# Linear attention with a gated feed-forward on eight cores: the old-state part of y moved from 32-row to 128-row tiles of TensorE, with the states widened by zeros on GpSimd

## The chip, the cores and the metric

The kernel runs on the 8 cores of one Trainium2 chip. Each core computes one of the 8 sequences of the batch by itself; nothing is exchanged between cores. The metric is the device time of one execution, in microseconds, of the slowest core. It is 137.56 us before the change (median of 3 runs, 137.38 to 137.63).

## The reference, cut to what matters

```python
x = L0_attn_x                                # (8, 512, 512): 8 sequences, 512 tokens, 512 features
xn = layernorm(x)
q, k, v = split(xn @ w_qkv.T, 3)             # 16 heads of 32
q, k = lrpe(q), lrpe(k)                      # [z*cos, z*sin]: a head's 32 features become 2 x 32
# chunks of 128 tokens, per head; s is the head's slope
scores = einsum('id,jd->ij', qi, ki) * exp(-s*(i-j)) * (i >= j)
o      = scores @ vi + (qi * exp(-s*(i+1))) @ state        # "new part" + "old-state part"
state  = exp(-s*128) * state + (ki * exp(-s*(127-j))).T @ vi
y = o of all heads;  s = y @ w_proj.T
g = silu(fp8(gelu(fp8(xn) @ fp8(wg0)) * (fp8(xn) @ fp8(wg1))) @ fp8(w_linear))     # 2048 hidden
out = x + s * g
```

## The kernel before

**Tiling.** The 16 heads are handled in 4 groups (`G = 4`) of 4 heads (`HG = 4`, `E = 32` features each), so a group fills 128 partitions. The 512 tokens are 4 chunks (`C = 4`) of 128 (`CH`). The 2048 hidden features of the feed-forward are 16 blocks (`HT`), each a step `ffn.n` with two products, gate and up. Everything of the attention is in float32 or in pairs of float16; a float32 product is carried out by TensorE in two passes, and each pass has its own record in the trace.

**Order.** Every engine walks through a list of steps written out by hand (the table `ORDER`). A step is a kind and a number: `y.2` is the y of head group 2. Engines meet only by semaphores, and each engine runs its list strictly in order. On TensorE the relevant stretch reads: `ffn.8 kv.1 score.1 ffn.9 y.0 ffn.10 k.3 kt.2 ffn.11 kv.2 score.2 ffn.12 y.1 ffn.13 q.3 kt.3 ffn.14 score.3 y.2 ffn.15 kv.3 most.0 y.3 most.1 ...`, and after it only the projection (`most`, `rest`) and the last linear layer (`lin`).

**One head group's life.** `kt.n` transposes k (line 754) and ScalarE copies it to `k_tok` (421). `kv.n` makes the chunks' increments of the state (776) in the PSUM bank `y_ps`. `state.n` on VectorE, lines 618 and 621, turns them into the running states in SBUF: `state[:, n % 2, c, part, :]`, where partition `h*32 + d` holds row `d` of head `h`'s state, 32 columns wide. `score.n` (764) makes the scores, `st.n` on VectorE (606) multiplies them with the decay mask. `qdec.n` makes `q_dec`, q times its decay (347 on GpSimd for groups 0 and 1, 595 on VectorE for groups 2 and 3). `y.n` (788 and 796) adds the two parts in `y_ps`, and ScalarE brings the result to `yT` (428).

**The y step.** The new part of a chunk is 4 products, one per head, with 128 rows (tokens) and 32 output columns: tiles of 128 x 32. The old-state part is 2 x 4 products, with 32 rows (the head's own features) and 32 output columns, at the tile positions on the array's diagonal: tiles of 32 x 32. The order within `y.n` is: new part of chunks 0 and 1, old part of 1 and 2, new part of 2 and 3, old part of 3. That makes 4 runs of products of one tile form.

**Waits around it.** `y.n` waits for `st.n`, `state.n` and `qdec.n`. `st.n` and `qdec.n` wait for `y.n-1` (they overwrite what it reads). `kt.n` waits for `st.n-1`, because both use the PSUM tensor `s_ps`. `kv.n` and `k.n` and `y.n` share the bank `y_ps`, so `kv.2` waits until `rotk.3` (line 577 on VectorE) has read what `k.3` left there, and `y.0` waits for `state.1`.

**VectorE between these steps.** It multiplies gate and up (`mul`, 627), converts and rounds them (`cast` 630, `act` 470), and scales and rounds the feed-forward's weights (`scale` 481, `round` 470). All of these read and write SBUF only. `st`, `state`, `rotk` and `rotq` have one input in PSUM.

**GpSimd** does 4 small steps of the layernorm at the start (`rstd`, lines 337 and 339, one element per partition), then `qdec.0` and `qdec.1`.

Of the kernel before, what the change touches and what calls it, by code (L numbers as in the profile page):

```python
# [32 lines left out]
P = 128  # L33
# [6 lines left out]
CH = 128  # L40
# [64 lines left out]
        rstd.0 rstd.1 rstd.2 rstd.3 qdec.0 qdec.1  # L105
# [24 lines left out]
def build(nc, x, w_qkv, w_proj, w_gating, w_linear, ident_th_d, decay_d, dec_d, out):  # L130
    ctx = ExitStack()
    with ctx:
# [3 lines left out]
        def sem(name):  # L136
# [10 lines left out]
        dec = sb("dec", [P, G * CH + HEADS + G], F32)  # L147
# [38 lines left out]
        kdec, bdec = dec[:, G * CH:G * CH + HEADS], dec[:, G * CH + HEADS:G * CH + HEADS + G]  # L186
        w_stage = [flat8[:, 0:KB * DIM], flat8[:, KB * DIM:2 * KB * DIM], yT[:, :, :].rearrange("p a b -> p (a b)")]
# [47 lines left out]
            sem("state_ready"), sem("y_ready"))  # L235

# [90 lines left out]
        def _(pool):  # L327
# [125 lines left out]
        def _(dve):  # L453
# [61 lines left out]
            for kind, n in steps("dve"):  # L515
# [65 lines left out]
                if kind == "v_dec":  # L581
                    if n == 0:
# [4 lines left out]
                        kdec[:, :].rearrange("p (h b) -> p h b", b=1).to_broadcast([P, HEADS, E]), ALU.mult).then_inc(vd_ready, 1)  # L587
                if kind == "qdec":
# [60 lines left out]
        def _(pe):  # L649
# [16 lines left out]
            for kind, n in steps("pe"):  # L666
# [112 lines left out]
                if kind == "y":  # L779
                    pe.wait_ge(st_ready, n + 1)  # L780
                    pe.wait_ge(state_ready, (C - 1) * (n + 1))
# [3 lines left out]
                    def new_part(c, first):  # L785
                        for h in range(HG):
                            rows = slice(h * E, (h + 1) * E)
                            ins = nc.tensor.matmul(y_ps[rows, c * CH:(c + 1) * CH], v_tok[:, c, n * P + h * E:n * P + (h + 1) * E],  # L788
                                                   st[:, h, c, :], start=first, stop=c == 0 or not first)
                        return ins  # L790

                    def old_part(c, first):
                        for part in range(2):
                            for h in range(HG):
                                rows = slice(h * E, (h + 1) * E)
# [3 lines left out]
                        return ins  # L799
# [39 lines left out]
def constants():  # L839
# [11 lines left out]
    return {"decay": decay, "dec": np.concatenate([qdec.reshape(P, G * CH), kdec, bdec], axis=1)}  # L851
# [28 lines left out]
```

## Time and profile before

| | |
|---|---|
| median of 3 runs (lowest, highest) | 137.56 us (137.38, 137.63) |
| the profiled execution's own time | 135.57 us |
| its span on the slowest core (core 2) | 133.8 us |
| spans of the 8 cores | 131.4, 133.2, 133.8, 131.6, 132.7, 132.6, 132.5, 133.2 us |
| granted TensorE clock, mean of each core | 0.993 to 1.000 |
| TensorE matmul busy | 125.2 us, 94% |
| VectorE busy | 96.1 us, 72% |
| ScalarE busy | 79.4 us, 59% |
| GpSimd busy | 9.1 us, 7% |

The span runs from the first to the last instruction of the core; the execution's own time contains in addition what lies around it, here 1.77 us. Matmuls are pipelined, so 94% busy says that TensorE rarely had nothing to do, not that it ran at its peak. In the rows of a timeline, "idle before" is the time in which that engine did nothing ahead of the row, and behind the arrow stands what ended it; "issue" means that it waited for nothing the profile shows.

### The profile page before, as it was taken

What the parts mean: (1) busy time and instruction counts of PE and PEld (TensorE: products, weight loads), DVE (VectorE), ACT (ScalarE), POOL (GpSimd) and SP (SyncE); (2) the same over time, 40 slices, a digit from 0 to 9 for tenths busy, and PEclk for the clock granted to TensorE, in tenths of its full rate; (3) what the DMA queues carried; (4) which work ended last, traced back from release to release, by engine and by line L of the source; (5) the groups of instructions that cost most, each with busy time, mean ns of one, the idle gap of its engine ahead of it and who ended that gap; (6) DMA issues with size and microseconds to landing.
All of it is one profiled execution on the core that took longest, in us unless ns stands there. A gap on an engine that the chain in (4) does not pass through costs nothing.

```text
span 133.8 us, 2983 instructions; the slowest of 8 cores (131.4 to 133.8 us)
## 1 busy us (share of the span) xinstructions
PE 125.2 (94%) x1212; PEld 66.2 (49%) x1212; DVE 96.1 (72%) x194; ACT 79.4 (59%) x127; POOL 9.1 (7%) x17
## 2 busy tenths in 40 slices
PE   6998989999999999999999949999999999999970
PEld 2366526454444445756664645557645444444420
DVE  0598999999999999999979893979393000255252
ACT  4599999999999976738577706636150200333300
POOL 2264000041000000000022000000000000000000
PEclk9999999999999999999999999999999999999998
DMA  3999999999998232744431457800000000022022
GB/s 83 238 334 386 398 244 163 331 413 332 331 318 290 32 137 69 250 162 157 143 110 65 156 143 205 256 37 5 5 0 5 0 0 0 0 78 78 0 78 78
DMA packets 6204, 20.44 MB, mean 153 GB/s; under 512 B 688, under 2 KB 816, under 8 KB 5936
## 3 DMA queue, kind: packets, MB, share of 16 engines
q1 hardware_dynamic: 6048, 20.20, 47.6%
q8 instruction: 9, 0.15, 0.5%
q10 hardware_dynamic: 144, 0.07, 0.2%
q14 instruction: 3, 0.02, 0.1%
HBM read 19.21 MB, written 1.05 MB: 151 GB/s over the span
## 4 chain that ended last, share of the span: by engine, by line
PE 65%; ACT 16%; DVE 9%; issue 3%; DMA 3%; DVEq 0%; ACTq 0%
PE s_ps L833 11%; PE s_ps L726 8%; PE gate_ps L741 8%; PE up_ps L741 7%; PE y_ps L714 6%; PE job_ps L821 5%; PE y_ps L796 5%; PE y_ps L788 3%; DMA ident_th<-in_ident_th 3%; PE s_ps L764 3%; PE up_ps L821 3%; PE gate_ps L821 3%; ACT wg L371 2%; PE s_ps L754 2%; PE job_ps L714 2%
## 5 line engine op out<-in xcount | busy, mean ns | idle before, releaser
L741 PE MATMUL gate_ps<-x,wg 128*128 128x512 fp8e4 (+1 forms) x68 | 16.7, 367 | 2.0 <-DVE wl L470 1.7
L741 PE MATMUL up_ps<-x,wg 128*128 128x512 fp8e4 x64 | 16.4, 379 | 0.0
L636 DVE SCALAR_TENSOR_TENSOR trig<-trig 128x512 bf16<-128x512 bf16 x4 | 2.8, 691 | 17.4 <-ACT trig L449 17.4
L833 PE MATMUL s_ps<-wpT,yT 128*128 128x512 f32 x32 | 14.4, 598 | 0.1
L440 ACT ACTIVATE act<-up_ps 128x512 bf16<-128x512 f32 x16 | 9.4, 585 | 6.2 <-PE up_ps L741 6.2
L440 ACT ACTIVATE gate<-gate_ps 128x512 bf16<-128x512 f32 x16 | 9.5, 592 | 6.0 <-PE gate_ps L741 5.5
L606 DVE TENSOR_TENSOR st<-s_ps,decay 128x2048 f32<-128x2048 f32 x4 | 9.2, 2289 | 2.7 <-PE y_ps L796 2.6
L407 ACT ACTIVATE gate<-gate 128x512 bf16<-128x512 bf16 x16 | 9.8, 626 | 0.3
L741 PEld LDWEIGHTS up_ps<-x,wg 128*128 128x128 f16 x64 | 6.3, 98 | 7.3
L741 PEld LDWEIGHTS gate_ps<-x,wg 128*128 128x128 f16 x68 | 5.9, 97 | 7.9 <-DVE wl L470 1.9
L833 PEld LDWEIGHTS s_ps<-wpT,yT 128*128 128x128 f32 x32 | 5.9, 190 | 6.8 <-issue 6.6
L446 ACT ACTIVATE trig<-job_ps 128x512 bf16<-128x512 f32 x2 | 1.2, 597 | 12.0 <-PE job_ps L821 12.0
L764 PE MATMUL s_ps<-q_rot,k_rot 32*128 32x128 f32 x256 | 8.3, 276 | 0.0
L627 DVE TENSOR_TENSOR act<-gate,act 128x512 bf16<-128x512 bf16 x16 | 6.4, 418 | 2.4 <-ACT act L440 2.2
L764 PEld LDWEIGHTS s_ps<-q_rot,k_rot 32*128 32x128 f32 x256 | 7.5, 186 | 0.9 <-issue 0.8
L371 ACT ACTIVATE wg<-ring 128x1024 f16<-128x1024 f32 x7 | 7.4, 1054 | 0.3 <-PE up_ps L741 0.3
L428 ACT ACTIVATE yT<-y_ps,old_back 128x512 f32<-128x512 f32 x3 | 2.1, 687 | 9.2 <-PE y_ps L796 9.2
L347 POOL TENSOR_TENSOR q_dec<-q_rot,dec 128x768 f32<-128x768 f32 x2 | 3.6, 1810 | 55.0 <-PE y_ps L796 38.8
L821 PE MATMUL job_ps<-wl,act 128*128 128x512 f16 x32 | 7.2, 379 | 0.0
L653 PE MATMUL gate_ps<-st 128*128 128x512 bf16 x14 | 5.9, 612 | 1.2 <-DVE st L458 1.2
L796 PE MATMUL y_ps<-q_dec,state 32*32 32x128 f32 x192 | 6.9, 272 | 0.0
L470 DVE TENSOR_SCALAR wg<-wg 128x1024 int16<-128x1024 int16 x16 | 6.5, 422 | 0.5
(109 smaller groups left out, 249.1 us busy)
## 6 DMA issues: line engine op xcount, KB each, us to landing
ring<-in_w_gating SPq DMA_DIRECT2D x16, 512.0 KB, 10.4
ring<-in_w_linear SPq DMA_DIRECT2D x8, 512.0 KB, 4.1
wl<-in_w_qkv SPq DMA_DIRECT2D x3, 512.0 KB, 9.2
xin<-in_x SPq DMA_DIRECT2D x4, 256.0 KB, 4.6
yT<-in_w_qkv SPq DMA_DIRECT2D x2, 512.0 KB, 18.1
decay<-in_decay SPq DMA_DIRECT2D x1, 1024.0 KB, 15.1
wpT<-in_w_proj SPq DMA_DIRECT2D x1, 1024.0 KB, 13.3
out<-xn SPq DMA_DIRECT2D x4, 256.0 KB, 2.0
```

The costliest lines, as they stand in the source:

```text
L371: nc.scalar.activation(piece_of(n), ring[:, slot, :], ACT.Copy, scale=F8).then_inc(act_scaled, 1)
L407: nc.scalar.activation(gate[:, n % GU_RING, :], gate[:, n % GU_RING, :], ACT.Gelu_apprx_tanh).then_inc(gelu_ready, 1)
L440: nc.scalar.activation(slot, ps[:, :], ACT.Copy, scale=1.0 / F8).then_inc(ready, 1)
L470: return nc.vector.tensor_scalar(bits, bits, RND16, RND16, ALU.add, ALU.subtract)
L606: nc.vector.tensor_tensor(st[:, :, :, :], s_ps[:, :, :].rearrange("p h (c i) -> p h c i", c=C), decay[:, n * HG:(n + 1) * HG, :].rearrange ...
L714: ins = nc.tensor.matmul(ps[:, toks], w[:, kb, :], xx[:, kb, toks], start=kb == 0 and m == 0, stop=kb == KB - 1 and m == len(parts) - 1)
L726: ins = nc.tensor.matmul(s_ps[:, n, :], xx[:, kb, toks], w[:, kb, cols], start=kb == 0 and m == 0, stop=kb == KB - 1 and m == 2)
L741: ins = nc.tensor.matmul(ps[:, c * CH:(c + size) * CH], wg8[:, n % W8_RING, i, kb, :], x8[:, c:c + size, kb, :], start=kb == 0, stop=kb == ...
L764: ins = nc.tensor.matmul(s_ps[:, h, toks], k_rot[rows, n, part, toks], q_rot[rows, n, part, toks], start=part == 0, stop=part == 1, tile_p ...
L796: ins = nc.tensor.matmul(y_ps[rows, c * CH:(c + 1) * CH], state[rows, n % 2, c - 1, part, :], q_dec[rows, part, c - 1, :], start=first and ...
L821: ins = nc.tensor.matmul(lin_ps[n][:, :], act8[:, k, n * P:(n + 1) * P], wl8[:, k, :], start=k == 0, stop=k == HT - 1)
L833: ins = nc.tensor.matmul(bank_part, yT[:, kb, n * P:(n + 1) * P], wpT[:, kb, cols], start=kb == 0, stop=kb == KB - 1)
```

## The change

The old-state part of y is computed in the tile form of the new part. For that, each state must have 128 rows: for head `h` the state block with the rows of the other three heads set to zero. A new step `pad.n` on GpSimd makes it: one product of `state` (repeated for 4 heads) with a new constant `own` (1 where the partition belongs to the head, else 0), 768 elements on each partition, into `wide[n]`. `wide[0]` lies in the upper half of `yT`, `wide[1..3]` in `k_rot[:, 0..2]`, which are free by then. The constant rides in the transfer of `dec` (4 more columns of 532).

`y.n` waits for `pad.n` (`wide_ready`) where it waited for `state.n`; `state.2` and `state.3` wait for `pad.0` and `pad.1` where they waited for `y.0` and `y.1`. Within `y.n` the order is now chunk by chunk: new part, then old part. GpSimd's list is `rstd.0 .. rstd.3 qdec.0 pad.0 pad.1 qdec.1 pad.2 pad.3`. The lists of the other engines are unchanged.

```diff
     "pool": """
-        rstd.0 rstd.1 rstd.2 rstd.3 qdec.0 qdec.1
+        rstd.0 rstd.1 rstd.2 rstd.3 qdec.0 pad.0 pad.1 qdec.1 pad.2 pad.3
     """,
...
+                if kind == "pad":
+                    pool.wait_ge(state_ready, (C - 1) * (n + 1))
+                    if n == 0:
+                        pool.wait_ge(small_in, 16)
+
+                        pool.wait_ge(wl_ready[V], G)
+                    else:
+
+                        pool.wait_ge(scores_done, n)
+                        pool.wait_ge(wide_ready, n)
+                    nc.gpsimd.tensor_tensor(
+                        wide[n], state[:, n % 2, :, :, :].rearrange("p c a e -> p (c a) e").rearrange("p n (h e) -> p n h e", h=1
+                                                                    ).to_broadcast([P, 2 * (C - 1), HG, E]),
+                        own.rearrange("p (n h e) -> p n h e", n=1, e=1).to_broadcast([P, 2 * (C - 1), HG, E]),
+                        ALU.mult).then_inc(wide_ready, 1)
...
                     if n >= 2:
 
-                        dve.wait_ge(y_done, n - 1)
+                        dve.wait_ge(wide_ready, n - 1)
...
                 if kind == "y":
                     pe.wait_ge(st_ready, n + 1)
-                    pe.wait_ge(state_ready, (C - 1) * (n + 1))
+                    pe.wait_ge(wide_ready, n + 1)
...
-                                ins = nc.tensor.matmul(y_ps[rows, c * CH:(c + 1) * CH], state[rows, n % 2, c - 1, part, :],
-                                                       q_dec[rows, part, c - 1, :], start=first and part == 0,
-                                                       stop=not first and part == 1, tile_position=(h * E, h * E))
...
-                    new_part(0, True)
-                    new_part(1, True)
-                    old_part(1, False)
-                    old_part(2, True)
-                    new_part(2, False)
-                    new_part(3, True)
-                    ins = old_part(3, False)
+                    for c in range(C):
                         for h in range(HG):
...
+                                                   st[:, h, c, :], start=True, stop=c == 0)
+                        if c >= 1:
+                            for part in range(2):
+                                for h in range(HG):
+                                    rows = slice(h * E, (h + 1) * E)
+                                    ins = nc.tensor.matmul(y_ps[rows, c * CH:(c + 1) * CH], wide[n][:, 2 * (c - 1) + part, h, :],
+                                                           q_dec[:, part, c - 1, :], start=False, stop=part == 1)
```

TensorE's instructions at `y.0` before (the two lines of `ffn.9` ahead of it, `ffn.10` behind it):

```order
L741 MATMUL up_ps<-x,wg 128x512 x3
L788 MATMUL y_ps<-st,v_tok 32x128 [waits qdec_ready,state_ready,st_ready]
L788 MATMUL y_ps<-st,v_tok 32x128 x7
L796 MATMUL y_ps<-q_dec,state 32x128 x16
L788 MATMUL y_ps<-st,v_tok 32x128 x8
L796 MATMUL y_ps<-q_dec,state 32x128 x8
L741 MATMUL gate_ps<-x,wg 128x512 [waits gate_bf,piece_ready]
```

and at `y.0` after; the old part's weights now lie in `yT` (that is `wide[0]`):

```order
L779 MATMUL up_ps<-x,wg 128x512 x3
L826 MATMUL y_ps<-st,v_tok 32x128 [waits qdec_ready,state_ready,wide_ready,st_ready]
L826 MATMUL y_ps<-st,v_tok 32x128 x7
L832 MATMUL y_ps<-q_dec,yT 32x128 x8
L826 MATMUL y_ps<-st,v_tok 32x128 x4
L832 MATMUL y_ps<-q_dec,yT 32x128 x8
L826 MATMUL y_ps<-st,v_tok 32x128 x4
L832 MATMUL y_ps<-q_dec,yT 32x128 x8
L779 MATMUL gate_ps<-x,wg 128x512 [waits gate_bf,piece_ready]
```

There are 40 products in both. The runs of one source follow each other in another order, and all 40 now have the tile form 128 x 32; the step has one more thing to wait for.

GpSimd's last instructions before (behind the layernorm):

```order
L339 TENSOR_TENSOR rstd<-var_eps,expo 128x1 [waits ln_var]
L347 TENSOR_TENSOR q_dec<-q_rot,dec 128x768 [waits q_ready,small_in]
L347 TENSOR_TENSOR q_dec<-q_rot,dec 128x768 [waits y_done,q_ready]
L132 UNCONDITIONAL_BRANCH
```

and after, where the outputs `yT` and `k_rot` are `wide[0]` and `wide[1..3]`:

```order
L346 TENSOR_TENSOR rstd<-var_eps,expo 128x1 [waits ln_var]
L370 TENSOR_TENSOR q_dec<-q_rot,dec 128x768 [waits q_ready,small_in]
L357 TENSOR_TENSOR yT<-state,dec 128x768 [waits wl_ready2,small_in,state_ready]
L357 TENSOR_TENSOR k_rot<-state,dec 128x768 [waits wide_ready,scores_done,state_ready]
L370 TENSOR_TENSOR q_dec<-q_rot,dec 128x768 [waits y_done,q_ready]
L357 TENSOR_TENSOR k_rot<-state,dec 128x768 [waits wide_ready,scores_done,state_ready] x2
L132 UNCONDITIONAL_BRANCH
```

Four instructions of the size of `qdec` are new on GpSimd, and `qdec.1` stands behind two of them.

## Rows read from the trace of the kernel before

**Rows 1.** The chain of waits (start, us, engine and output), the first half of y.0

```profile
66.51 0.57 PE y_ps L788 x16
67.08 1.00 PE y_ps L796 x32
```

**Rows 2.** Timeline, core 2, weight loads of y.0 (start, us, engine line op)

```profile
66.44 0.38 PEld L788 LDWEIGHTS y_ps<-st,v_tok 128*32 128x32 f32 x16 [0.42 <-issue]
...
68.59 0.37 PEld L796 LDWEIGHTS y_ps<-q_dec,state 32*32 32x32 f32 x16 [0.20 <-issue]
```

**Rows 3.** Timeline, core 1: GpSimd's qdec.0 and VectorE beside it

```profile
30.81 1.82 POOL L347 TENSOR_TENSOR q_dec<-q_rot,dec 128x768 f32<-128x768 f32 x1 [18.83 <-DMA dec<-in_dec]
32.35 0.29 DVE L542 SCALAR_TENSOR_TENSOR wpair<-wmax 128x1 f32<-128x1 f32 x1
```

**Rows 4.** Timeline, core 2: the same VectorE instruction, GpSimd idle

```profile
32.51 0.16 DVE L542 SCALAR_TENSOR_TENSOR wpair<-wmax 128x1 f32<-128x1 f32 x1
```

**Rows 5.** Timeline, core 0: GpSimd's rstd.3 beside scale.0 and round.0 of VectorE

```profile
11.05 0.69 DVE L481 TENSOR_SCALAR wg<-ring 128x1024 f16<-128x1024 f32 x1 [0.36 <-DMA ring<-in_w_gating]
11.08 1.16 POOL L339 TENSOR_TENSOR rstd<-var_eps,expo 128x1 f32<-128x1 f32 x1
11.78 0.43 DVE L470 TENSOR_SCALAR wg<-wg 128x1024 int16<-128x1024 int16 x1
```

**Rows 6.** Timeline, core 2: GpSimd's rstd.0

```profile
6.00 0.57 POOL L339 TENSOR_TENSOR rstd<-var_eps,expo 128x1 f32<-128x1 f32 x1
```

**Rows 7.** Timeline, core 2: VectorE from round.11 to state.1, shortened

```profile
60.68 0.42 DVE L470 TENSOR_SCALAR wg<-wg 128x1024 int16<-128x1024 int16 x1
...
61.34 0.29 DVE L470 TENSOR_SCALAR act<-act 128x512 int16<-128x512 int16 x1
...
65.58 0.60 DVE L621 SCALAR_TENSOR_TENSOR state<-state,dec,y_ps 128x64 f32<-128x64 f32 x2
```

**Rows 8.** Timeline, core 2: st.1, qdec.1, rotk.3 and kv.2

```profile
69.37 2.29 DVE L606 TENSOR_TENSOR st<-s_ps,decay 128x2048 f32<-128x2048 f32 x1 [0.47 <-PE y_ps L796]
69.41 1.81 POOL L347 TENSOR_TENSOR q_dec<-q_rot,dec 128x768 f32<-128x768 f32 x1 [38.85 <-PE y_ps L796]
74.17 1.22 DVE L577 SCALAR_TENSOR_TENSOR k_rot<-y_ps,trig 128x1024 f32<-128x1024 f32 x1
75.97 0.63 PE L776 MATMUL y_ps<-v_dec,k_tok 128*32 128x32 f32 x48
```

**Rows 9.** Timeline, core 2: ffn.12, the idle time before mul.12, qdec.2 and y.2

```profile
80.33 1.04 PE L741 MATMUL gate_ps<-x,wg 128*128 128x512 fp8e4 x4 [1.74 <-DVE wl L470]
83.24 0.43 DVE L627 TENSOR_TENSOR act<-gate,act 128x512 bf16<-128x512 bf16 x1 [2.25 <-ACT act L440]
92.03 0.95 DVE L595 TENSOR_TENSOR q_dec<-q_rot,dec 128x768 f32<-128x768 f32 x1
93.69 0.64 PE L788 MATMUL y_ps<-st,v_tok 128*32 128x128 f32 x16
```

**Rows 10.** Waits, core 2 (us in total, times, longest): VectorE before scale.15 and rotq.3

```profile
DVE q_rot L577 <- PE job_ps L714: 0.5, 1, 0.5
DVE wg L481 <- PE up_ps L741: 0.4, 1, 0.4
```

**Rows 11.** Timeline, core 0: ffn.12

```profile
78.06 1.04 PE L741 MATMUL gate_ps<-x,wg 128*128 128x512 fp8e4 x4
```

**Rows 12.** Timeline, core 2: st.3, state.3, qdec.3 and mul.15 ahead of y.3

```profile
96.61 2.29 DVE L606 TENSOR_TENSOR st<-s_ps,decay 128x2048 f32<-128x2048 f32 x1 [2.12 <-PE y_ps L796]
99.17 0.60 DVE L621 SCALAR_TENSOR_TENSOR state<-state,dec,y_ps 128x64 f32<-128x64 f32 x2
99.68 0.95 DVE L595 TENSOR_TENSOR q_dec<-q_rot,dec 128x768 f32<-128x768 f32 x1
100.55 0.42 DVE L627 TENSOR_TENSOR act<-gate,act 128x512 bf16<-128x512 bf16 x1
```

**Rows 13.** Timeline, core 2, weight loads: y.3

```profile
101.75 0.38 PEld L788 LDWEIGHTS y_ps<-st,v_tok 128*32 128x32 f32 x16 [0.76 <-issue]
```

More of the change, by code:

```diff
@@ L146, in build @@
         ident_th = sb("ident_th", [P, P + G], F32)
-        dec = sb("dec", [P, G * CH + HEADS + G], F32)
+        dec = sb("dec", [P, G * CH + HEADS + G + HG], F32)
         wmax = sb("wmax", [P, 3, 2], F32)
@@ L186, in build @@
         kdec, bdec = dec[:, G * CH:G * CH + HEADS], dec[:, G * CH + HEADS:G * CH + HEADS + G]
+        own = dec[:, G * CH + HEADS + G:G * CH + HEADS + G + HG]
+        wide_size = (C - 1) * 2 * HG * E
+        wide = [(yT[:, 2:4, :].rearrange("p g t -> p (g t)") if g == 0 else
+                 k_rot[:, g - 1, :, :].rearrange("p a t -> p (a t)"))[:, 0:wide_size].rearrange(
+                     "p (n h e) -> p n h e", n=2 * (C - 1), h=HG) for g in range(G)]
         w_stage = [flat8[:, 0:KB * DIM], flat8[:, KB * DIM:2 * KB * DIM], yT[:, :, :].rearrange("p a b -> p (a b)")]
@@ L235, in build @@
             sem("state_ready"), sem("y_ready"))
+        wide_ready = sem("wide_ready")
         gate_done, up_done, gate_bf, up_bf, gelu_ready, act_bf, act_f16, act_ready = (
@@ L587, in _ @@
                         kdec[:, :].rearrange("p (h b) -> p h b", b=1).to_broadcast([P, HEADS, E]), ALU.mult).then_inc(vd_ready, 1)
+                if kind == "pad":
+                    dve.wait_ge(state_ready, (C - 1) * (n + 1))
+                    if n == 0:
+                        dve.wait_ge(small_in, 16)
+                        dve.wait_ge(wl_ready[V], G)
+                    else:
+                        dve.wait_ge(scores_done, n)
+                        dve.wait_ge(wide_ready, n)
+                    nc.vector.tensor_tensor(
+                        wide[n], state[:, n % 2, :, :, :].rearrange("p c a e -> p (c a) e").rearrange("p n (h e) -> p n h e", h=1
+                                                                    ).to_broadcast([P, 2 * (C - 1), HG, E]),
+                        own.rearrange("p (n h e) -> p n h e", n=1, e=1).to_broadcast([P, 2 * (C - 1), HG, E]),
+                        ALU.mult).then_inc(wide_ready, 1)
                 if kind == "qdec":
@@ L780, in _ @@
                     pe.wait_ge(st_ready, n + 1)
-                    pe.wait_ge(state_ready, (C - 1) * (n + 1))
+                    pe.wait_ge(wide_ready, n + 1)
                     pe.wait_ge(qdec_ready, n + 1)
                     wait_y_bank(kind, n)
-                    def new_part(c, first):
+                    for c in range(C):
                         for h in range(HG):
@@ L788, in new_part @@
                             ins = nc.tensor.matmul(y_ps[rows, c * CH:(c + 1) * CH], v_tok[:, c, n * P + h * E:n * P + (h + 1) * E],
[L789 to L795, printed above, removed]
-                                ins = nc.tensor.matmul(y_ps[rows, c * CH:(c + 1) * CH], state[rows, n % 2, c - 1, part, :],
-                                                       q_dec[rows, part, c - 1, :], start=first and part == 0,
-                                                       stop=not first and part == 1, tile_position=(h * E, h * E))
-                        return ins
-                    new_part(0, True)
-                    new_part(1, True)
-                    old_part(1, False)
-                    old_part(2, True)
-                    new_part(2, False)
-                    new_part(3, True)
-                    ins = old_part(3, False)
+                                                   st[:, h, c, :], start=True, stop=c == 0)
[5 more added lines that the diff above has]
+                                                           q_dec[:, part, c - 1, :], start=False, stop=part == 1)
                     ins.then_inc(y_done, 1)
@@ L850, in constants @@
     bdec = np.exp(-sg * CH).astype(np.float32)
-    return {"decay": decay, "dec": np.concatenate([qdec.reshape(P, G * CH), kdec, bdec], axis=1)}
+    own = (head[:, None] == np.arange(HG)[None, :]).astype(np.float32)
+    return {"decay": decay, "dec": np.concatenate([qdec.reshape(P, G * CH), kdec, bdec, own], axis=1)}
 def laid_out(L0_attn_w_qkv, L0_attn_w_proj, L0_attn_theta, L0_ffn_w_gating, L0_ffn_w_linear):
```

## The prediction
> **What bounds the kernel now.** I read first the spans of the cores (131.4 to 133.8 us, clock at full speed on all), then the page's busy shares: TensorE 94%, VectorE 72%, GpSimd 7%. TensorE carries the chain of waits through nearly all of the second half, so what shortens TensorE's work there shortens the kernel, as long as nobody else becomes late. The chain inside y.0 [rows 1] shows its four runs: three of 16 records take 0.57 us each, the one of 32 records takes 1.00 (two of the four stand there, the other two repeat the 0.57). The weight loads of the same stretch [rows 2] show why a run has a fixed part: ahead of each change of the tile form the loader sits idle, 0.20 us with nothing to wait for but "issue". Then I looked at who gates y: on VectorE, the rows between the states are packed without a pause for 4 us [rows 7], so VectorE is the second chain, only just hidden: state.1 ends at 65.58 + 0.60 = 66.18, y.0 starts at 66.44 [rows 2, 7]. Last I looked for places where GpSimd and VectorE work at the same time, since that is what the change multiplies [rows 3 to 6].
>
> **The change part by part**
>
> *The tiles on TensorE (a gain).* 16 more records in a run cost 1.00 - 0.57 = 0.43 to 0.44 us, so a run is 0.13 us fixed plus 0.44 per 16 records. Both forms of 16 records take the same: their loads 0.38 and 0.37 us [rows 2], so widening from 32 to 128 rows costs nothing per product. Before: 3 x 0.57 + 1.01 = 2.72 us for 80 records. After: one run of 80, 0.13 + 5 x 0.44 = 2.33. That is 0.39 less for each y, 1.56 for the four.
>
> The Trainium skill has a rule that speaks against it (TensorE: Matmul & The Clock Gate, Part 3, "What overlaps and what doesn't"): a weight load overlaps running matmuls only where its row group differs, which the diagonal 32 x 32 tiles have and full-height column tiles don't. By that rule every load of the widened part would stand alone. The trace disagrees: the new part's full-height tiles load at the same pace. The sum is unchanged by it.
>
> *GpSimd and VectorE together (the main cost).* Each pad is a product of 768 elements from SBUF, the size of qdec on GpSimd: 1.81 us [rows 8]; the bounds are VectorE's 0.95 for the same size [rows 9] and twice 1.81, I take 1.81. What it does to VectorE: on core 1, qdec.0 runs on GpSimd until 32.63; an instruction of VectorE with two inputs in SBUF that starts at 32.35 ends at 32.64 after 0.29 us, where it takes 0.16 on core 2 with GpSimd idle [rows 3, 4]. It ended when GpSimd ended. The other way round, GpSimd's one-element rstd, 0.57 us undisturbed [rows 6], took 1.16 on core 0 beside two VectorE conversions and ended at 12.24, right behind the second (12.21) [rows 5]. But qdec.1 beside st.1, whose big input is in PSUM, has its plain 1.81 and leaves st.1 at 2.29 [rows 8]. So the two seem to exclude each other whenever VectorE works from SBUF with two inputs or in its fast conversions, which is nearly all of its work beside the pads.
>
> The Trainium skill says it outright (SBUF — State Buffer, "Who interferes with whom"): VectorE's second port pair is shared with GpSimd as an exclusive lock, held for the whole instruction, whoever comes first. The rows above agree in both directions, though the only instruction of VectorE that they show held is a tiny one.
>
> I take it that GpSimd, once between two VectorE instructions, holds VectorE for 1.81. Bounds: 0 (they don't disturb each other) and 1.81 for each.
>
> *pad.0.* It can start at about 60.8, behind state.0, while round.11 runs until 61.10; in the next gap it gets in and holds act.3 (61.34) until about 63.1, +1.75 [rows 7]. VectorE has no pause up to state.1, so this ends at 67.9 and y.0, which waits for state.1 (one bank) anyway, starts at 68.0 in place of 66.44. It ends at 70.33 in place of 69.16.
>
> *pad.1 and qdec.1.* pad.1 starts behind state.1 and holds the mul/cast/act/scale work behind it: 1.81 more. qdec.1 used to run beside st.1 at no cost; now VectorE is late, qdec.1 comes (after y.0) into that same SBUF work and holds it again: 1.81. VectorE's pause of 0.47 is used up. st.1: 69.37 + 1.75 + 1.81 + 1.81 - 0.47 = 74.3, to 76.6. kt.2 waits for it, to 76.7. rotk.3: 74.17 + 4.9 = 79.1, to 80.3. kv.2 waits for that: 80.4 in place of 75.97, +4.4 [rows 8].
>
> *pad.2, and what is given back.* TensorE idles 1.74 before ffn.12 on core 2 and not at all on core 0, which reaches it at 78.06 in place of 80.33 [rows 9, 11]; the releaser named there does not fit what ffn.12 waits for, and I leave its cause open. A wait that differs by core and has nothing to do with y may be covered by the new ones. VectorE idles 2.25 before mul.12. By TensorE alone y.2 would then be late by 4.4 - 1.74 - 0.39 (y.1) = 2.3. By VectorE: its work ended at 83.24 - 2.25 = 81.0, now 81.0 + 4.5 (the 4.9 of st.1 less 0.4 that it idles before scale.15) + 1.81 = 87.3, so mul.12 is late by 4.1; less 0.5 that it idles before rotq.3, and less 0.7 that lie between the end of qdec.2 (92.98) and y.2 (93.69) [rows 9, 10], y.2 is late by 3.0 (rounded up from 2.9). The later of the two counts: +3.0.
>
> *pad.3.* Counted from the start of st.3, state.3 ends at 99.77 - 96.61 = 3.16, and y.3 started at 101.75 - 96.61 = 5.14 [rows 12, 13], bound by most.0. Alone, pad.3 would end at 3.2 + 1.81 = 5.0: just hidden. But qdec.3 runs from 3.07 to 4.02, has two SBUF inputs, and mul.15 starts at 3.94, before it ends; so pad.3 runs from 4.36 to 6.2. y.3 starts 1.0 later. (If pad.3 got in at 4.02, 0.7; if it had to let all of mul, cast and act pass, 1.7.)
>
> *The other edits.* The earlier release of state.2 and state.3 and the four more columns of dec are worth nothing: state.2 waits for kv.2, kv.3 is later still, and dec landed before anybody used `own`. No DMA moves.
>
> *The sum,* against the profiled execution: y.2 starts +3.0 (the gains of y.0 and y.1 are in it), its own gain -0.39, y.3 +1.0, its gain -0.39: +3.2. Behind y.3 TensorE works without a wait to the end. Span 133.8 to 137.0; the execution's own time 135.57 to 138.8. The median of the runs is 2.0 above that execution; on it the sum gives 140.8 us. What would be too little for this measurement to tell from no change is 0.2%, 0.3 us.
>
> **The rivals**
>
> *Nobody holds anybody: faster.* TensorE's 1.56 comes out whole, pad.0 to pad.2 lie in spare time (pad.0 would end at 62.7, y.0 starts at 66.44), and pad.3 is just hidden, which decides from the moment that it ends over 0.1 us later. 137.56 - 1.56 + 0.1 = 136.1. For it: 1.81 and 2.29 unchanged side by side [rows 8], and only a tiny instruction seen held. Against it: rows 3 to 5.
>
> *GpSimd gives way.* VectorE keeps its pace and the pads stretch, as rstd.3 did [rows 5]. pad.0 has 66.44 - 60.8 - 1.81 = 3.8 us to spare, pad.1 and pad.2 more. pad.3 would wait for VectorE's work to run out, y.3 +1.7: 137.56 - 1.56 + 1.7 = 137.7, from 137.1 to 138.3. For it: rows 5. Against it: VectorE's dependent instructions leave gaps of 0.04 us (11.74 to 11.78 in rows 5) in which a waiting GpSimd can get in, and rows 3 show that it then keeps what it has.
>
> *Longer holds.* pads above 1.81 (both inputs are repeated patterns), or the 1.74 not given back: +4.7 to +6, 142.3 to 143.6.
>
> **How the numbers follow.** The forecast (holds, 139.3 to 142.3 as its own range: one hold less, or 1.5 more) 0.62; no disturbance 0.15; GpSimd gives way 0.18; longer holds 0.05. Faster by over 0.2%: 0.15 + 0.03 = 0.18. Within: 0.06, from the middle case. Slower: 0.62 + 0.05 + 0.09 = 0.76. The range that leaves 2 in 10 out reaches from 136.8, above the case without disturbance, to 142.8.
>
> **What would show it.** In the changed kernel's profile: y.0 as one run of about 2.3 us without idle 0.20 in it (the tiles); conversions of VectorE of about 2 us beside the pads in place of 0.29 to 0.43 (the holds), or in their place pads of 3 us or more (GpSimd gives way), or neither; y.0 at 68 and kv.2 at about 80 on core 2; st.1 later than qdec.1; y.3 waiting for GpSimd, about 6.1 us behind the start of st.3. I would be wrong if VectorE's busy time stays at 96 us.

## The result

The changed kernel takes 137.94 us in the median of 22 runs (136.44 to 153.66). The kernel before, run beside it 22 times, takes 137.47. Both medians contain runs in which one die ran at a lower clock; over the runs without that the ratio is **1.0139, interval 1.0112 to 1.0166**, some 1.9 us slower. The forecast was 140.8, range 136.8 to 142.8: the direction came as forecast and the time lies in the range, but the loss is 1.9 us where the sum said 3.2. By the time alone the forecast's mechanism is not confirmed: 137.94 lies below the 139.3 to 142.3 that the prediction gave its own case, and inside the 137.1 to 138.3 of its rival "GpSimd gives way". What tells the two apart is in the traces.

The profiled execution took 137.80 us; before it was 135.57.

| | before | after |
|---|---|---|
| span on the slowest core (core 2 in both) | 133.8 us | 136.0 us |
| VectorE busy | 96.1 us, 72% | 102.1 us, 75% |
| GpSimd busy | 9.1 us, 7% | 16.3 us, 12% |
| TensorE busy | 125.2 us, 94% | 124.3 us, 91% |

The page of after, busy time and share by engine:

```profile
PE 124.3 (91%) x1212; PEld 66.9 (49%) x1212; DVE 102.1 (75%) x194; ACT 79.4 (58%) x127; POOL 16.3 (12%) x21
```

Of the 2.2 us between the two spans, 0.8 lie ahead of st.0, where no pad has run yet. VectorE executes the same 194 instructions and is busy 6.0 us longer. GpSimd has four more instructions, 7.2 us. The groups by line and shape tell where VectorE's 6.0 us are; first after, then before (busy us, mean ns of one):

```profile
L665 DVE TENSOR_TENSOR act<-gate,act 128x512 bf16<-128x512 bf16 x16 | 10.3, 656 | 0.9 <-ACT act L463 0.9
L493 DVE TENSOR_SCALAR wg<-wg 128x1024 int16<-128x1024 int16 x16 | 8.1, 522 | 0.3
L668 DVE TENSOR_SCALAR act<-act 128x512 f16<-128x512 bf16 x16 | 5.7, 368 | 0.2
```

```profile
L627 DVE TENSOR_TENSOR act<-gate,act 128x512 bf16<-128x512 bf16 x16 | 6.4, 418 | 2.4 <-ACT act L440 2.2
L470 DVE TENSOR_SCALAR wg<-wg 128x1024 int16<-128x1024 int16 x16 | 6.5, 422 | 0.5
L630 DVE TENSOR_SCALAR act<-act 128x512 f16<-128x512 bf16 x16 | 4.5, 289 | 0.2
```

The same instructions, 16 each: +3.9, +1.6 and +1.2 us, 6.7 together (the 6.0 count overlapping instructions once). That is no slowdown of all of them but of five single ones, the same five on all eight cores. In what follows, a "hold" is such an instruction of VectorE that starts beside one of GpSimd and ends only behind it. The timeline of after, core 2, shows each beside the GpSimd instruction (all of it is 0.8 us later than in before: st.0 starts at 57.90 in place of 57.11):

```profile
61.64 1.58 POOL L357 TENSOR_TENSOR yT<-state,dec 128x768 f32<-128x768 f32 x1 [30.11 <-DVE state L659]
61.81 1.55 DVE L668 TENSOR_SCALAR act<-act 128x512 f16<-128x512 bf16 x1
...
68.16 2.02 DVE L665 TENSOR_TENSOR act<-gate,act 128x512 bf16<-128x512 bf16 x2
68.32 1.58 POOL L357 TENSOR_TENSOR k_rot<-state,dec 128x768 f32<-128x768 f32 x1 [5.10 <-DVE state L659]
...
70.94 2.31 POOL L370 TENSOR_TENSOR q_dec<-q_rot,dec 128x768 f32<-128x768 f32 x1 [1.05 <-PE y_ps L832]
71.51 2.03 DVE L493 TENSOR_SCALAR wg<-wg 128x1024 int16<-128x1024 int16 x1
73.46 2.28 DVE L644 TENSOR_TENSOR st<-s_ps,decay 128x2048 f32<-128x2048 f32 x1
...
80.98 1.58 POOL L357 TENSOR_TENSOR k_rot<-state,dec 128x768 f32<-128x768 f32 x1 [7.72 <-DVE state L659]
81.15 1.69 DVE L665 TENSOR_TENSOR act<-gate,act 128x512 bf16<-128x512 bf16 x1
...
102.11 0.95 DVE L633 TENSOR_TENSOR q_dec<-q_rot,dec 128x768 f32<-128x768 f32 x1
102.27 2.11 POOL L357 TENSOR_TENSOR k_rot<-state,dec 128x768 f32<-128x768 f32 x1 [19.71 <-DVE state L659]
102.98 1.69 DVE L665 TENSOR_TENSOR act<-gate,act 128x512 bf16<-128x512 bf16 x1
```

Read the ends. cast.3 (61.81) ends at 63.36, pad.0 at 63.22; the conversion's own time is 0.29. The multiply at 81.15 ends at 82.84, pad.2 at 82.56, own time 0.42. (The row at 68.16 is two multiplies, and the second is the one beside pad.1.) So VectorE starts its instruction a little behind GpSimd's, stands, and comes to an end 0.1 to 0.3 us behind it: +1.27 for each of the four pads. The fifth is round.13 at 71.51, held to the end of qdec.1 (73.25) and past it: +1.6. In before, qdec.1 had begun together with st.1 and held nobody [rows 8]; now st.1 starts at 73.46, 0.2 us behind qdec.1's end. GpSimd is held as well: pad.3 starts at 102.27 and has 2.11 in place of 1.58 with VectorE's qdec.3 running until 103.06; qdec.1 has 2.31 in place of 1.81, with a weight conversion of VectorE running ahead of round.13.

The matmuls of y.0, after, core 2, and then the product behind y.0 in before, core 2:

```profile
68.39 0.64 PE L826 MATMUL y_ps<-st,v_tok 128*32 128x128 f32 x16 [1.09 <-DVE state L659]
68.82 0.65 PE L832 MATMUL y_ps<-q_dec,yT 128*32 128x128 f32 x16
...
70.71 1.04 PE L779 MATMUL gate_ps<-x,wg 128*128 128x512 fp8e4 x4
```

```profile
69.16 1.04 PE L741 MATMUL gate_ps<-x,wg 128*128 128x512 fp8e4 x4
```

One run without idle time inside, from its first product at 68.39 to `ffn.10` at 70.71: 2.32 us with the change of form behind it, where the prediction put 2.33. Before it was 2.72, from 66.44 [rows 2] to 69.16.

To see where the program loses time I set each stage against the start of st.0 of its own core, on the cores that show no idle time of TensorE ahead of ffn.12 (its cause is looked for further down):

| us behind st.0's start | y.0 | st.1 | kv.2 | ffn.12 | y.2 | y.3 | end of span |
|---|---|---|---|---|---|---|---|
| before, cores 0 and 3 | 9.33 | 12.26 | 18.85 | 21.41 | 34.77 | 42.83 | 74.75 |
| after, cores 3 and 7 | 10.49 | 15.56 | 21.38 | 23.93 | 36.88 | 44.85 | 76.39 |
| difference | +1.16 | +3.30 | +2.53 | +2.52 | +2.11 | +2.02 | +1.64 |
| forecast of the difference | +1.55 | +4.9 | +4.4 | | +3.0 | +3.6 | +3.2 |

### The profile page after: what moved, and what is told of

Same layout as the page of the kernel before. It is cut to its first block, busy times and chain, and to the rows that moved or that the text cites. A ratio compares the mean times of both kernels' runs of the same rounds, so it can differ in the third digit from the quotient of the medians.

```text
span 136.0 us, 2991 instructions; the slowest of 8 cores (133.0 to 136.0 us)
## 1 busy us (share of the span) xinstructions
PE 124.3 (91%) x1212; PEld 66.9 (49%) x1212; DVE 102.1 (75%) x194; ACT 79.4 (58%) x127; POOL 16.3 (12%) x21
## 4 chain that ended last, share of the span: by engine, by line
PE 53%; DVE 19%; ACT 16%; issue 6%; DMA 4%; DVEq 0%; ACTq 0%
PE s_ps L859 10%; PE s_ps L764 8%; PE job_ps L847 5%; PE gate_ps L779 5%; PE up_ps L779 4%; PE y_ps L752 4%; DMA ident_th<-in_ident_th 4%; DVE act L665 3%; PE s_ps L802 3%; DVE st L644 3%; PE y_ps L832 3%; PE up_ps L847 3%; PE gate_ps L847 3%; DVE wg L493 2%; PE y_ps L826 2%
## 5 line engine op out<-in xcount | busy, mean ns | idle before, releaser
L665 DVE TENSOR_TENSOR act<-gate,act 128x512 bf16<-128x512 bf16 x16 | 10.3, 656 | 0.9 <-ACT act L463 0.9
L357 POOL TENSOR_TENSOR k_rot<-state,dec 128x768 f32<-128x768 f32 x3 | 5.3, 1757 | 32.5 <-DVE state L659 32.5
L493 DVE TENSOR_SCALAR wg<-wg 128x1024 int16<-128x1024 int16 x16 | 8.1, 522 | 0.3
L826 PE MATMUL y_ps<-st,v_tok 128*32 128x128 f32 x128 | 5.9, 275 | 1.3 <-DVE state L659 1.1
```

The costliest lines, as they stand in the source:

```text
L493: return nc.vector.tensor_scalar(bits, bits, RND16, RND16, ALU.add, ALU.subtract)
L665: nc.vector.tensor_tensor(up, gate[:, n % GU_RING, :], up, ALU.mult).then_inc(act_bf, 1)
```

## The experiments

**Which half of the change costs.** The tiles alone and the products alone:

```diff
 # e1_tiles: GpSimd as before; y's weights are the free buffers as they are, not the states
-        rstd.0 rstd.1 rstd.2 rstd.3 qdec.0 pad.0 pad.1 qdec.1 pad.2 pad.3
+        rstd.0 rstd.1 rstd.2 rstd.3 qdec.0 qdec.1
-                    pe.wait_ge(wide_ready, n + 1)
+                    pe.wait_ge(state_ready, (C - 1) * (n + 1))
 # e2_pads: the changed kernel, but y written as in the kernel before (32-row tiles)
```

> The old-state part in 128x32 tiles as after the change, but the four pads are left out (the weights of the old part are whatever lies there, so y is not the reference's) and y waits for its state as before. My theory (TensorE's gain is real, the loss comes from GpSimd holding VectorE): 4 x 0.39 = 1.56 us faster than before, ratio 0.989 (0.986 to 0.992), VectorE busy back at 96 us, y.0 on time. Rival (the wide tiles themselves cost, or their gain is swallowed by waits elsewhere, such as the idle time before ffn.12): ratio 0.997 to 1.01.

> The four pads on GpSimd as after the change, but y computed in the old 32x32 tiles from the plain states; nobody on TensorE waits for a pad. My theory (holds): VectorE's instructions beside the pads and beside qdec.1 last 1.27 and 1.6 us longer, VectorE busy 102 us, y.0 late by about 1.5, kv.2 by about 3: 2.5 to 4 us slower than before, ratio 1.018 to 1.03. Rival (the loss of the changed kernel comes from TensorE's new waits for the pads): ratio 1.000 to 1.004.

Measured: e1_tiles 136.56 us, ratio 0.9972 (0.9926 to 1.0018); e2_pads 139.19 us, 1.0170 (1.0087 to 1.0252). The products alone make the kernel slower, by a little less than the 1.018 to 1.03 expected, with an interval that reaches into it; the rival, TensorE's new waits for the pads, is out, since e2_pads has none of them. The tiles alone missed their expectation in time: 0.9972 is the rival's value, and the interval leaves out the 0.986 to 0.992 expected. The stages show the gain where no wait takes it back. On core 1, which nothing disturbs, y.0 to ffn.10 takes 2.33, and the span from st.0 ends at 73.23 in place of 74.75: 1.5 of the 1.56 us. Over all cores the median is 74.7 against 75.8, and core 7, the slowest, ends at 77.5: TensorE idles 2.5 us there until 89.3, for st.2, which came late behind a weight transfer that VectorE had waited for. Timeline of e1_tiles, core 1:

```profile
66.72 0.64 PE L826 MATMUL y_ps<-st,v_tok 128*32 128x128 f32 x16
67.19 0.62 PE L832 MATMUL y_ps<-q_dec,yT 128*32 128x128 f32 x16
...
68.50 0.62 PE L832 MATMUL y_ps<-q_dec,yT 128*32 128x128 f32 x16
69.05 1.04 PE L779 MATMUL gate_ps<-x,wg 128*128 128x512 fp8e4 x4
```

On six of its eight cores e2_pads has st.1 at 15.56, as the changed kernel has: with the holds it is VectorE that sets st.1, so y.0's faster tile is worth nothing there, and three tiles are left, 1.17. The undisturbed sum is +2.53 at kv.2, +0.31 for TensorE's wait for pad.3 (which e2_pads doesn't have: its y.3 starts 5.14 behind st.3, after's 5.45), and -1.17: +1.67, for the +1.64 of the table. The medians over the cores, 75.8 for before, 78.5 for e2_pads and 77.4 for after, agree with it within 0.3 us; the idle times ahead of ffn.12 are in them.

**Where else the product can be made.**

```diff
 # e3_act: four scaled copies per product on ScalarE, at pad.n in its list
+                    for h in range(HG):
+                        ins = nc.scalar.activation(wide[n][:, :, h, :], state[:, n % 2, :, :, :].rearrange("p c a e -> p (c a) e"),
+                                                   ACT.Copy, scale=own[:, h:h + 1])
 # e4_dve: the same product on VectorE, at pad.n in its list
-        scale.11 state.0 round.11
+        scale.11 state.0 round.11 pad.0
-        scale.103 round.103 mul.12
+        scale.103 round.103 pad.1 mul.12
```

> The changed kernel with the pads on ScalarE: four scaled copies of 192 elements per pad, one per head, put where ScalarE idled (behind up.8, up.11, up.13 and gelu.15). My theory: ScalarE does not hold VectorE, a pad is 4 x 0.36 = 1.45 us there; VectorE busy 96 us, y.0 on time, y.3 late by at most 0.3; the tiles' gain comes out: ratio 0.988 to 0.994. Rival (widening costs wherever it is done, by latency or by ScalarE's own queue): ratio 0.998 to 1.01.

> The changed kernel with the pads on VectorE itself: one product of 0.95 us each, pad.0 behind round.11, pad.1 behind round.103, pad.2 ahead of rotq.3, pad.3 ahead of qdec.3. My theory: VectorE gets 3.8 us more of its own work (busy 100 us) but no holds; on the path only pad.0 (0.7 at y.0, half of it absorbed before st.1) and perhaps 0.3 at pad.2: ratio 0.990 to 0.998. Rival (a microsecond of VectorE costs the same whether it works or is held): ratio 1.000 to 1.01.

Measured: e3_act 136.66 us, ratio 0.9924 (0.9858 to 0.9989), as expected, and the first version that beats both kernels. ScalarE's four copies take 1.48 us and hold nobody; VectorE is back at 96.0 us. (On core 6 one instruction is still held, round.13, by qdec.1; more on it below.) Timeline of e3_act, core 1:

```profile
63.02 1.48 ACT L447 ACTIVATE yT<-state,dec 128x192 f32<-128x192 f32 x4
```

e4_dve: 137.32 us, ratio 1.0115 (1.002 to 1.0209), where 0.990 to 0.998 was expected: a miss. The product has 0.95 us there, as assumed, and y.0 starts 0.76 later; but on six of eight cores y.1 starts at the same 25.2 us behind st.0, whatever time ffn.12 had. I had put pad.1 behind round.103, which VectorE reaches late, so y.1 waits for its weights until 82.0. That this wait is all of the miss is not shown. Timeline of e4_dve, core 2:

```profile
79.59 1.04 PE L779 MATMUL gate_ps<-x,wg 128*128 128x512 fp8e4 x4 [0.86 <-DVE wl L493]
...
81.05 0.95 DVE L621 TENSOR_TENSOR k_rot<-state,dec 128x768 f32<-128x768 f32 x1
...
82.11 0.64 PE L826 MATMUL y_ps<-st,v_tok 128*32 128x128 f32 x16 [0.61 <-issue]
```

**What a hold is.** Half of each product, and a fill in its place:

```diff
 # g1_half: heads 0 and 1 alone, 384 elements
-                        wide[n], ...to_broadcast([P, 2 * (C - 1), HG, E]),
+                        wide[n][:, :, 0:2, :], ...to_broadcast([P, 2 * (C - 1), 2, E]),
 # g4_memset: 768 elements, nothing read
+                    nc.gpsimd.memset(wide[n], 0.0).then_inc(wide_ready, 1)
```

> The changed kernel with each of GpSimd's four masked products cut to heads 0 and 1, 384 elements per partition in place of 768; heads 2 and 3 of the widened states are not written, so the old-state part of y is wrong there. Theory (a VectorE instruction under a GpSimd product stands until that product ends, whatever its length): the products take 0.8 to 1.0 us in place of 1.58, and VectorE's multiply or conversion under each takes 0.5 to 0.7 us more than its own time in place of 1.27. Rival (the hold is a piece of its own, of about 1.3 us, once per product): VectorE's instructions under the products still take 1.2 to 1.3 us more and end well after the product. First-half y then begins at 9.7 to 9.9 us behind the start of the first states in place of 10.49, and the last span shortens by about 1 us.

> The changed kernel with each masked product replaced by a GpSimd fill of the same 768 elements with zeros, which reads nothing; the old-state part of y is therefore zero. Theory (what holds VectorE is GpSimd's use of the memory port, reading or writing): the fill, of some 0.5 to 1.3 us, holds the conversion cast.3 and the multiplies mul.7 and mul.11 as the product did, each until the fill's end. Rival one (only the conversions, the fast one-input form, are held): cast.3 is 0.3 to 1 us longer and the multiplies keep 0.42 us. Rival two (it is GpSimd's two-operand form that holds): all of them keep their own 0.29 and 0.42 us.

Each ran once: g1_half 136.93 us, g4_memset 137.69, where the kernel before had a median of 138.76 in the same session. g1_half: the products take 0.94 us and cast.3 takes 0.92 (+0.63); y.0 starts at 9.86, as expected. With the first two holds half as long, round.13 starts ahead of qdec.1 again, the fifth hold is gone, and st.1 starts at 12.68 in place of 15.56. The length of the hold follows that of the product, as the theory has it, less 0.3 us: 1.27 for 1.58, 0.63 for 0.94. Timeline of g1_half, core 2:

```profile
60.83 0.94 POOL L357 TENSOR_TENSOR yT<-state,dec 128x384 f32<-128x384 f32 x1 [30.42 <-DVE state L659]
61.00 0.92 DVE L668 TENSOR_SCALAR act<-act 128x512 f16<-128x512 bf16 x1
```

g4_memset tells the kinds apart. Timeline of g4_memset, core 2:

```profile
62.43 0.95 POOL L357 MEMSET yT<- 128x768 f32 x1 [28.17 <-DVE state L655]
62.62 0.91 DVE L664 TENSOR_SCALAR act<-act 128x512 f16<-128x512 bf16 x1
...
68.32 0.76 DVE L661 TENSOR_TENSOR act<-gate,act 128x512 bf16<-128x512 bf16 x2
68.46 0.74 POOL L357 MEMSET k_rot<- 128x768 f32 x1 [5.08 <-DVE state L655]
...
79.37 0.95 POOL L357 MEMSET k_rot<- 128x768 f32 x1 [6.45 <-DVE state L655]
79.57 0.42 DVE L661 TENSOR_TENSOR act<-gate,act 128x512 bf16<-128x512 bf16 x1
80.02 0.45 DVE L664 TENSOR_SCALAR act<-act 128x512 f16<-128x512 bf16 x1
```

The conversion under the fill is held to its end (0.91 in place of 0.29; the one at 80.02 only for the fill's last 0.3 us: 0.45). The multiplies, two inputs, run through at their own 0.42 beside the fill, where the masked product held them for 1.27. So for a GpSimd instruction that reads nothing my theory (everything is held) failed, and rival one of the expectation came. The Trainium skill (SBUF — State Buffer, "Who interferes with whom") puts it so: VectorE's fast one-input conversions take the port pair shared with GpSimd against any GpSimd instruction; a VectorE instruction with two SBUF inputs contends only with GpSimd's reads. The trace agrees with both halves.

**The idle time before ffn.12.** The prediction left the cause of TensorE's idle time ahead of ffn.12 open, and it makes the cores differ. It stands at the same place of the program on 6 of 8 cores in before and in after. Timelines of before and of after, core 2:

```profile
76.53 2.07 PE L764 MATMUL s_ps<-q_rot,k_rot 32*128 32x128 f32 x64
80.33 1.04 PE L741 MATMUL gate_ps<-x,wg 128*128 128x512 fp8e4 x4 [1.74 <-DVE wl L470]
```

```profile
79.83 2.07 PE L802 MATMUL s_ps<-q_rot,k_rot 32*128 32x128 f32 x64
83.56 1.04 PE L779 MATMUL gate_ps<-x,wg 128*128 128x512 fp8e4 x4 [1.67 <-issue]
```

In after the profile names nobody who would have released it ("issue"). The profile also records transfers of instructions (in one queue nine of 16 KB on each core), and one of them fits. The table has it beside the moment at which TensorE goes on with ffn.12, and the time from the start of the last product ahead of it to that moment (0.2 us where there is no stop):

| | transfer | TensorE goes on | start to start |
|---|---|---|---|
| before, core 2 | 77.3 to 79.08 | 80.33 | 2.0 |
| before, core 1 | 77.1 to 78.67 | 79.80 | 1.5 |
| before, cores 0 and 3 | 72.8 to 73.8 | no stop | none |
| after, core 2 | 81.2 to 82.19 | 83.56 | 1.9 |
| after, core 6 | 79.2 to 80.71 | 81.98 | 1.4 |
| after, cores 3 and 7 | 76.7 to 77.7 | no stop | none |

On all twelve cores with the stop TensorE goes on 1.1 to 1.4 us after the transfer has landed. To test it, the same work with more instructions ahead of it: the warm-up matmuls at the start cut into pieces. (The expectations speak of 28 matmuls; it is 14, so 42 more matmuls with a weight load each, 84 instructions; 156 where the second group is cut as well.)

```diff
             for i in range(WARM_UP):
-                nc.tensor.matmul(gate_ps[:, :], warm[:, 0:P], warm, start=True, stop=True)
+                for j in range(4):
+                    nc.tensor.matmul(gate_ps[:, j * CH:(j + 1) * CH], warm[:, 0:P], warm[:, j * CH:(j + 1) * CH], start=True, stop=True)
```

> The products written on ScalarE (four scaled copies each), as in the faster version, and TensorE's first 28 warm-up matmuls cut into four of 128 columns each: the same work, 84 more instructions ahead of everything. Theory (the idle before the first gate matmul of unit 12 is TensorE waiting for its next 16 KB of instructions, which a transfer brings at 77 to 79 us): the point where it stands lies 84 instructions earlier in the program, within the first-half outputs or the second states, and no core has it at unit 12; the gap lies 84 matmuls or loads before the record where it was, in other words at the same record count. Rival (it waits there for VectorE or ScalarE): the gap stays in front of unit 12's gate, at a record count higher by 84 to 168. Time within 1 us of 136.6 in either case.

> As the run with 84 more instructions, with the second group of warm-up matmuls cut as well, 156 more in all. Theory (instructions arriving late): the standing point lies 156 instructions earlier, in the second states or before them, at the same record count as before, 0 to 2.5 us long by core. Rival: the gap stays in front of unit 12's gate. Time within 1 us of 136.6 by either; if the point comes to lie where TensorE runs 512-column matmuls, up to 1.5 us less on the slowest core.

> The kernel before with TensorE's first 28 warm-up matmuls cut into four of 128 columns each: the same work and arithmetic, 84 more instructions ahead, nothing else. Theory (the idle before unit 12's gate is TensorE waiting for its next instructions): it is gone on all 8 cores, that gate starts at 21.4 us behind the start of the first states on every core, as it does on the two cores of the kernel before that had no gap, and the time is 1 to 1.5 us under before, ratio 0.989 to 0.994. Rival (it waits there for VectorE's product or plane): the gap stays, 1.1 to 2.0 us on six cores, ratio 1.00.

| | us | ratio to before | interval | cores with the stop before ffn.12 |
|---|---|---|---|---|
| e3_act | 136.66 | 0.9924 | 0.9858 to 0.9989 | 7 of 8 |
| f1_shift84 (e3_act + 84) | 135.00 | 0.9713 | 0.9650 to 0.9776 | 0 of 8 |
| f2_shift156 (e3_act + 156) | 135.89 | 0.9738 | 0.9642 to 0.9834 | 0 of 8 |
| h1_before84 (before + 84) | 135.65 | 0.9869 | 0.9805 to 0.9934 | 0 of 8 |

The stop is gone on every core of the three lower ones, in the kernel before too, where ffn.12 now starts at 21.41 to 21.42 on all eight. Timeline of h1_before84, core 2:

```profile
76.91 2.07 PE L765 MATMUL s_ps<-q_rot,k_rot 32*128 32x128 f32 x64
78.91 1.04 PE L742 MATMUL gate_ps<-x,wg 128*128 128x512 fp8e4 x4
```

There are ten transfers now: one comes at 67.6 to 69.8, and the next one at 76.6 to 79.2. On core 2 of h1_before84 that one is under way (77.83 to 79.41) when TensorE goes on at 78.91 without a stop, so a transfer as such stops nobody; it seems to matter only when TensorE needs what it brings. The rival, a wait for VectorE or ScalarE, can't explain it: neither has a different instruction or order. Half of my expectation failed: I had said that the stop would be met 84 instructions earlier in the program, at the same count. No core stops there. So it is shown that the stop goes with the instruction count and with the transfer; what decides when a transfer starts (72.8 on two cores of before, 77 on six) stays open. Stops of 0.8 to 2.6 us, from start to start, are left further on, mostly before kt.3 and the scores behind it; those stay at their place in the program, and there VectorE's st or rotq ends the wait (VectorE itself was late by a weight transfer). They are waits for data. In the profiled execution of h1_before84 they take back most of the gain: its median core ends 75.5 us behind st.0, that of before 75.8, and its slowest core takes 134.2 us against 133.8. The ratio of 0.9869, a little under the 0.989 to 0.994 expected, is measured over the runs; where that 1.3% arises, these profiles don't show. f1_shift84 was 1.6 us under its expected 136.6, outside the 1 us allowed.

**The change, free of that stop.**

> The changed kernel with the same 84 more instructions. Theory (the change costs what VectorE loses under GpSimd's products, less what the tiles give): against the kernel before with 84 more it is 1.4 to 1.9 us slower, as the cores without a gap show (76.42 against 74.75 us from the first states to the end), so its ratio to before is 1.001 to 1.006. Rival (part of the change's loss was that it shifted where instructions arrive): it comes within 0.5 us of the kernel before with 84 more.

> Products 0 to 2 on ScalarE and the last one on GpSimd as in the change, with the 84 more instructions. Theory (pad.3 is in the way of the last y only): third y as in the version with all four on ScalarE; the last y starts 0.2 to 0.5 us later behind the fourth states (5.4 us in place of 5.1), the time 0.2 to 0.5 us above that version. Rival (the held multiply of unit 15 delays the FFN's end too): 1.3 us above it.

> All four products on ScalarE, tiles as in the change, 84 more instructions: the fastest version so far, timed again beside the other three on one chip. Theory (four tiles of 0.39 us less than before, no hold): 1.2 to 1.6 us under the kernel before with 84 more, ratio to before 0.976 to 0.984. Rival (ScalarE's 1.1 to 1.5 us per product come back as waits of the FFN): within 0.5 us of it.

| | us | ratio to before | interval |
|---|---|---|---|
| h1_before84 | 135.65 | 0.9869 | 0.9805 to 0.9934 |
| h2_after84 | 137.47 | 1.0014 | 0.9975 to 1.0053 |
| h3_pad3_84 | 135.66 | 0.9854 | 0.9761 to 0.9947 |
| h4_act84 | 135.63 | 0.9881 | 0.9813 to 0.9949 |

h2 is 1.8 us above h1, inside the 1.4 to 1.9 expected: the change's loss doesn't come from where its instructions lie. h3: the last y starts 5.44 us behind st.3 in place of 5.13, +0.31, which is what pad.3 costs; in the time this can't be seen (135.66 us against 135.63 for h4_act84, which has a loss of its own).

h4 missed. It is the kernel of f1_shift84 once more, expected 1.2 to 1.6 us under h1, and it equals it. Its profiled execution differs from that of f1_shift84 most at one stage: on 7 of 8 cores st.1 starts at 14.0 to 14.5 in place of 11.86. First the timeline of f1_shift84, core 7, then of h4_act84, core 7:

```profile
68.00 0.69 DVE L515 TENSOR_SCALAR wl<-ring 128x1024 f16<-128x1024 f32 x1 [0.17 <-DMA ring<-in_w_linear]
68.61 0.42 DVE L504 TENSOR_SCALAR wg<-wg 128x1024 int16<-128x1024 int16 x1
69.14 2.29 DVE L655 TENSOR_TENSOR st<-s_ps,decay 128x2048 f32<-128x2048 f32 x1
69.18 1.81 POOL L370 TENSOR_TENSOR q_dec<-q_rot,dec 128x768 f32<-128x768 f32 x1 [37.19 <-PE y_ps L844]
```

```profile
69.42 0.70 DVE L515 TENSOR_SCALAR wl<-ring 128x1024 f16<-128x1024 f32 x1 [1.12 <-DMA ring<-in_w_linear]
69.74 2.04 POOL L370 TENSOR_TENSOR q_dec<-q_rot,dec 128x768 f32<-128x768 f32 x1 [37.52 <-PE y_ps L844]
70.03 2.03 DVE L504 TENSOR_SCALAR wg<-wg 128x1024 int16<-128x1024 int16 x1
71.98 2.28 DVE L655 TENSOR_TENSOR st<-s_ps,decay 128x2048 f32<-128x2048 f32 x1
```

A weight transfer lands about 1 us later, the last round before st.1 then meets qdec.1, and is held for 1.6 us. It is the fifth hold of the changed kernel, this time without any pad. Six profiled versions have the faster tile and no pad on GpSimd ahead of st.1 (e1_tiles, e3_act, f1, f2, h3, h4). The hold is there on 10 of their 48 cores, and the order of two starts decides it. Counted from st.0, qdec.1 starts at 11.90 (11.99 on the core shown above). On nine cores the round starts at 11.97 to 12.39 and is held; on the tenth the conversion ahead of it, at 11.99, is. On the other 38 the round starts at 11.88 or earlier and has its 0.42. The kernel before shows none of it on 16 profiled cores (its own and h1's): with the slower tile qdec.1 starts at 12.30, and the latest round, on core 2 of h1_before84, is at 12.12, just ahead of it:

```profile
69.62 0.42 DVE L470 TENSOR_SCALAR wg<-wg 128x1024 int16<-128x1024 int16 x1
69.80 1.91 POOL L347 TENSOR_TENSOR q_dec<-q_rot,dec 128x768 f32<-128x768 f32 x1 [38.21 <-PE y_ps L797]
```

So both count: the transfer must be late, and y.0's faster tile makes a smaller lateness enough. Against the earliest round seen, at 11.07, the round may come 1.2 us late in the kernel before and 0.8 us with the faster tile. The tile's gain of 0.4 us can cost a hold of 1.6. That this is why h4 equals h1 over the runs is likely but not shown, as one execution of each was profiled.

## Why the prediction was right and where it was off

- **Bound of the kernel, tiles: as forecast.** 2.32 us for y.0 against 2.33, no idle time in the run, and 1.5 us in all on an undisturbed core of e1_tiles. In the changed kernel only three of the four count, since st.1 is VectorE's. The forecast subtracted only those of y.2 and y.3, as it had y.2 on VectorE's path. The rule on row groups that the prediction quotes from the Trainium skill, by which the loads of full-height tiles stand alone, does not bind here: all 80 of y.0 fit into the 2.32 us.
- **GpSimd holds VectorE: as forecast, in kind.** Five holds, all seen, at the instructions named or the one beside: pad.0 held cast.3, the instruction ahead of act.3. The two-sided exclusion of rows 3 to 5 was the right reading for products that read SBUF; for a fill it goes too far, as g4_memset shows. "Nobody holds" and "GpSimd gives way" are both excluded: VectorE's busy time went to 102.1, and three of the four pads took 1.58.
- **The size of a hold: the term that was mis-sized.** I put 1.81 for each. The pad takes 1.58, not qdec's 1.81, though it has the same 768 elements, and the held instruction loses 1.27, for it starts 0.17 behind the pad, ends 0.1 to 0.3 behind it, and 0.3 to 0.4 of that time is its own work. Four at 1.27 and one at 1.6: up to pad.2 that is 5.4 us of VectorE where the sum had 7.2.
- **st.1 and kv.2:** +3.30 for +4.9 at st.1, from 1.27 + 1.27 + 1.6 = 4.14, less 0.84: VectorE's idle time ahead (0.47 of rows 8, 0.21 for a transfer) and an overlap of starts. kv.2 +2.53 for +4.4. The chain was right, its length too long by the same term, and by 0.3 more of slack between st.1 and kv.2 (0.8 where the sum had 0.5: rotk.3 follows st.1 0.35 us sooner, and kv.2 follows rotk.3's end after 0.15 where it was 0.6).
- **"1.74 given back": wrong.** It stays, 1.67 on core 2, as it is TensorE's instructions that are late, and they move with TensorE. The prediction had left its cause open and yet booked it in TensorE's path: without it that path would have come to +4.0 at y.2, above VectorE's +3.0, and the sum to 4.2. So this error hid part of the first: that the sum came out no further from the measured loss is in part luck.
- **y.2:** +2.11 for +3.0. The rule "the later of TensorE and VectorE" gave VectorE; in fact it is kv.2's +2.5 less the 0.39 of y.1, which is TensorE's path.
- **pad.3:** +0.31 for +1.0, y.3 5.4 us behind st.3 and not 6.1. pad.3 got in earlier than assumed: it starts at 102.27 under qdec.3, as soon as the state is there, and ends at 104.38, 1.3 us behind qdec.3. The expected order (pad.3 behind mul.15) was wrong; it holds mul.15.
- **The sum** was +3.2, measured +1.64 on undisturbed cores and some +1.9 in the runs. The direction and the mechanism were right, the size 1.7 to 2 times too large.

## What to carry to other kernels

An engine at 7% is not free: what counts is what its instruction shuts out. Before moving work to GpSimd, look at what VectorE does in that stretch. Here a hold cost the GpSimd instruction's length less about 0.3 us, once per instruction, and again for the one that the delay pushed into new company. Look also at which of the two starts first: qdec.1 did no harm in the kernel before because it started behind the last round, and 0.4 us gained on TensorE were enough to put it ahead on some cores. ScalarE made the same product in 1.48 us without holding anybody. And where cores of one program differ by a whole microsecond at one point, look at the instruction transfers too: with 84 instructions more at the start and its work unchanged, the kernel before was 1.3% faster over the runs, and the stop was gone on all eight cores.

## What the runs showed of the hardware that I had not expected

- A masked product of 768 elements on GpSimd takes 1.58 us where qdec's of 768 takes 1.81; 384 elements take 0.94, a fill of 768 takes 0.74 beside multiplies and 0.95 beside a conversion.
- Ahead of ffn.12, TensorE stood for 0.8 to 2.0 us (from start to start) until 1.1 to 1.4 us after a 16 KB instruction transfer had landed. The Trainium skill (Runtime: NRT & Kernel Launch, "Instruction fetch mechanics") has the fetches in blocks of 16 KiB and hidden behind the pace at which instructions go out. The trace agrees on the size. It does not on the hiding: on 6 of 8 cores of either kernel the transfer at ffn.12 isn't hidden.
- The same kernel in two sessions (f1_shift84, h4_act84) took 135.00 and 135.63 us in the median, and its two profiles have one stage some 2.2 us apart on 7 cores, behind a weight transfer that landed 1 us later. Two ratios against before, 0.9713 and 0.9881, have intervals that don't meet. Of the 1.7% between them, 1.1% is the kernel before, at 138.7 us in the one session and 137.2 in the other. The interval of one session is therefore not the whole uncertainty, and that h4, f1 and h1 differ in truth is not shown.
